# A new order of the tail, and LoRA A of the next chunk behind the second half of down

### Which function is being tuned?

```python
def lora_add(base, inp, A, B):                      # A, B chosen by itok, one for each 32 rows
    t = einsum('bri,bni->bnr', A[itok], inp)
    return base + einsum('bor,bnr->bno', B[itok], t) * 0.5
gate = lora_add(x @ W_gate.T, x, A_gate, B_gate)    # 512 -> 1376
up   = lora_add(x @ W_up.T,   x, A_up,   B_up)
act  = silu(gate) * up
y    = lora_add(act @ W_down.T, act, A_down, B_down)  # 1376 -> 512

def activation_quant(x): scale = 127 / clip(max|x| of the row, 1e-5); return clip(round(x*scale), -128, 127) / scale
def weight_quant(w):     scale = 1 / clip(mean|w|, 1e-5);             return clip(round(w*scale), -1, 1) / scale
g = activation_quant(y) @ weight_quant(w_gate).T
u = activation_quant(y) @ weight_quant(w_up).T
h = square(relu(g)) * u
out = x + activation_quant(h) @ weight_quant(w_down).T
```

### Which lines change?

In the loop, LoRA A of chunk i+1 stands behind the second half of down instead of ahead of it; the first pair of a chunk does all its dense products, then waits for the LoRA operands, then does its LoRA products; VectorE writes an output between the two rows' scales. At the end, blocks 0 to 2 of the tail move into the last chunk's body, around its down products, and its two FFN downs go to another pair of banks; the banks of the blocks are taken in turns of three; down of row 0 stands behind block 11 (before: 10), that of row 1 behind the last block (before: 13); the last row is turned before row 4's down (before: after it), and outputs and relus are ordered to match.

```diff
@@ -144,7 +144,7 @@
         yq = rbuf
         relu = rbuf
 
-        tail_relu_to = [gact[:, n].rearrange("p a n -> p (a n)") for n in range(2)] + [rbuf[:, 0]]
+        tail_relu_to = [gact[:, n].rearrange("p a n -> p (a n)") for n in (1, 0)] + [rbuf[:, 0]]
         q = sb("q", [P, TILES, H], BF16)
         qT = sb("qT", [P, TILES, KH, P], BF16)
         qT_kept = [sb(f"qT_kept{n}", [P, TILES, KH, P], BF16) for n in range(KEPT)]
@@ -412,10 +412,10 @@
 
         TAIL = [(n, t) for n in (0, 1, None) for t in range(FSTEPS)]
         TAIL_ROWS = [(n, row) for n in (0, 1, None) for row in range(TILES)]
-        TAIL_DOWN = {10: 0, 13: 1}
+        TAIL_DOWN = {11: 0}
         TBANKS = 3
-        TAIL_DOWN_TO = [ps_t, ps_x, ps_t, ps_x, ps_g[0], ps_u[0]]
-        TAIL_BANK = [banks[3 if t == 1 else 1 if t == 2 else (0, 2, 1)[t % TBANKS]] for t in range(len(TAIL))]
+        TAIL_DOWN_TO = [ps_t, ps_x, ps_t, ps_g[0], ps_o[0], ps_o[1]]
+        TAIL_BANK = [banks[(t - 1) % TBANKS if t else 3] for t in range(len(TAIL))]
         CUT = 8 * P
         FFNS = NCH - 1 - KEPT
         FBASE = FSTEPS * FFNS
@@ -894,8 +894,6 @@
                 pe.matmul(ps_t[:, 0:3], ones, wsum3[:, :], start=True, stop=True).then_inc(s_wtot, 1)
 
             def gate_up(i, fresh=False):
-                pe.wait_ge(s_bgu, 16 * SLOT * (i + 1))
-                pe.wait_ge(s_tst, 16 * (i - 1))
                 for at, (kind, n, bank) in enumerate(STEPS):
                     before = [step for step in STEPS[:at] if step[2] == bank]
                     if before:
@@ -904,7 +902,11 @@
                         pe.wait_ge(s_y, TILES * (i - 2 - KEPT) + bank + 1)
                     elif bank == 2:
                         pe.wait_ge(s_yr, TILES * i)
-                    if fresh and at == 0:
+                    if at == 0:
+                        if not fresh:
+                            dense_pair(n, bank)
+                        pe.wait_ge(s_bgu, 16 * SLOT * (i + 1))
+                        pe.wait_ge(s_tst, 16 * (i - 1))
                         lora_pair(n, bank)
                     elif kind == "p":
                         gate_up_pair(n, bank)
@@ -968,9 +970,21 @@
                                    start=(k == 0), stop=(k == KF - 1))
                 mm.then_inc(s_e, 1)
 
-            def ffn_down(i, s):
+            def ffn_down(i, s, to=ps_u):
                 pe.wait_ge(s_qhT[s], 16 * i)
-                down_rows(ps_u[s], qhT[:, s])
+                down_rows(to[s], qhT[:, s])
+
+            def tail_step(t):
+                kept, n = TAIL[t]
+                if t == 1:
+                    pe.wait_ge(s_tstd, NCH)
+                elif t == TBANKS:
+                    pe.wait_ge(s_yr, TILES * NCH)
+                elif t > TBANKS:
+                    pe.wait_ge(s_h, FBASE + t - TBANKS + 1)
+                if kept is None and n == 0:
+                    pe.wait_ge(s_qT, 16 * TILES * NCH)
+                ffn_block(n, TAIL_BANK[t], qT if kept is None else qT_kept[kept])
 
             def body(i, fresh=False, last=False):
                 beside = not isinstance(i, int) or i > KEPT
@@ -991,15 +1005,27 @@
                     dense_half(1, 1, 1)
                     return
                 lora_a_down(i, ps_g[0], beside)
-                if beside:
+                if not beside:
+                    lora_a(i + 1)
+                elif last:
                     taken(i, "f", FSTEPS - 1)
-                if not last:
+                    tail_step(0)
+                down(i, 1)
+                if last:
+                    tail_step(1)
+                elif beside:
+
+                    taken(i, "f", FSTEPS - 1)
                     lora_a(i + 1)
-                down(i, 1)
                 if fresh:
                     pe.wait_ge(s_w3, NP)
                 down_lora(i)
-                if beside:
+                if last:
+                    pe.wait_ge(s_h, FBASE + 1)
+                    ffn_down(i - KEPT, 0, banks[3])
+                    tail_step(2)
+                    ffn_down(i - KEPT, 1, banks[3])
+                elif beside:
                     ffn_down(i - KEPT, 0)
                     ffn_down(i - KEPT, 1)
                 else:
@@ -1013,14 +1039,6 @@
             with pe.Fori(2 + KEPT, LAST) as i:
                 body(i)
             body(LAST, last=True)
-
-            def tail_step(t):
-                kept, n = TAIL[t]
-                if t >= TBANKS:
-                    pe.wait_ge(s_h, FBASE + t - TBANKS + 1)
-                if kept is None and n == 0:
-                    pe.wait_ge(s_qT, 16 * TILES * NCH)
-                ffn_block(n, TAIL_BANK[t], qT if kept is None else qT_kept[kept])
 
             def tail_turn(banks_to):
                 pe.wait_ge(s_idb, 16)
@@ -1035,26 +1053,22 @@
             def tail_down(n):
                 kept, row = TAIL_ROWS[n]
                 pe.wait_ge(s_qhT_tail[n], 16 if n < TAIL_N - 1 else 2)
-                if n in (2, 3):
+                if n < 3:
                     pe.wait_ge(s_y, RBASE + n - 1)
-                elif n >= 4:
+                elif n == 3:
+                    pe.wait_ge(s_h, FBASE + len(TAIL) - 1)
+                else:
                     pe.wait_ge(s_h, FBASE + len(TAIL) - NBLK + 1)
                 down_rows(TAIL_DOWN_TO[n], tail_qhT_of(kept)[:, row])
 
-            pe.wait_ge(s_y, RBASE - 1)
-            tail_step(0)
-            tail_step(1)
-            pe.wait_ge(s_y, RBASE)
-            tail_step(2)
-            tail_step(3)
-            pe.wait_ge(s_yr, TILES * NCH)
-            for t in range(4, len(TAIL)):
+            for t in range(TBANKS, len(TAIL)):
                 tail_step(t)
                 if t in TAIL_DOWN:
                     tail_down(TAIL_DOWN[t])
-            for n in range(2, TAIL_N - 1):
+            for n in range(1, 4):
                 tail_down(n)
             tail_turn(banks[1])
+            tail_down(4)
             tail_down(5)
 
         @block.scalar
@@ -1302,8 +1316,10 @@
                 act.wait_ge(s_f, FBASE + t + 1)
                 if t == 0:
                     act.wait_ge(s_alo, PAIRS * NCH)
+                elif t == 1:
+                    act.wait_ge(s_tstd, NCH)
                 elif t == 2:
-                    act.wait_ge(s_q, TILES * NCH)
+                    act.wait_ge(s_q, TILES * LAST + 1)
                 elif t >= TBANKS:
                     act.wait_ge(s_h, FBASE + t - TBANKS + 1)
                 r = tail_relu_to[t % TBANKS][:, 0:c1 - c0]
@@ -1329,10 +1345,11 @@
                 nc.scalar.copy(to[:, 8:KF - 1].rearrange("p k n -> p (k n)"), src[1][:, 0:(KF - 9) * P])
                 nc.scalar.copy(to[0:FL, KF - 1], src[1][0:FL, (KF - 9) * P:(KF - 8) * P]).then_inc(done, 1)
 
+            tail_relu(0)
+            tail_relu(1)
             y_round(LAST, 0)
-            tail_relu(0)
             y_round(LAST, 1)
-            for t in range(1, len(TAIL)):
+            for t in range(2, len(TAIL)):
                 tail_relu(t)
                 if t % NBLK == 1 and t > NBLK:
                     tail_round(t // NBLK - 1)
@@ -1629,17 +1646,16 @@
                 h_scale(TILES * done + 1, FSTEPS * (done + 1), hbuf[:, 1], 1)
                 qh_store(TILES * done + 1, qh[:, 1], hbuf[:, 1], None if fresh else (s_qhT[1], 16 * done))
                 t_d_lanes(i)
-                if not last:
-                    t_gu_rows(i + 1, 0)
-                    t_gu_rows(i + 1, 1)
-                    d_scale(i, 0)
-                    d_scale(i, 1)
+                if last:
+                    return
+                t_gu_rows(i + 1, 0)
+                t_gu_rows(i + 1, 1)
+                d_scale(i, 0)
                 output(TILES * done, ps_u[0], 0, xres[:, 0], (s_xres, 16 * TILES * (done + 1)))
-                if not last:
-                    q_store(i, 0)
+                d_scale(i, 1)
+                q_store(i, 0)
                 output(TILES * done + 1, ps_u[1], 1, xres[:, 1], (s_xres, 16 * TILES * (done + 1)))
-                if not last:
-                    q_store(i, 1)
+                q_store(i, 1)
 
             split_x(0)
             for n in range(8):
@@ -1707,14 +1723,16 @@
                 output(RBASE + n, TAIL_DOWN_TO[n], tail_column(kept, row), tail_xres_of(kept)[:, row],
                        (s_xres_kept, 16 * TILES * KEPT) if kept is not None else (s_xres, 16 * TILES * (FFNS + 1)))
 
+            tail_h(0)
             d_scale(LAST, 0)
             d_scale(LAST, 1)
+            tail_h(1)
+            output(RBASE - 2, ps_t, 0, xres[:, 0], (s_xres, 16 * TILES * FFNS))
             q_store(LAST, 0)
             tail_hunit()
-            tail_h(0)
+            tail_h(2)
+            output(RBASE - 1, ps_x, 1, xres[:, 1], (s_xres, 16 * TILES * FFNS))
             q_store(LAST, 1)
-            tail_h(1)
-            tail_h(2)
             tail_scale(0)
             for n in range(1, TAIL_N - 1):
                 for t in range(NBLK * n, NBLK * n + NBLK):
@@ -1726,7 +1744,6 @@
```

(3 more changed lines are left out.)

### What does the profiler show before the change?

How to read it: one execution, slowest core, us unless ns; L and a number is a source line. 1 busy time by engine, 2 the same in 40 slices (tenths; PEclk the granted TensorE clock), 3 DMA queues, 4 the chain that set the end, 5 groups by cost and what they waited for, 6 DMA issues and landing times.

```text
span 1020.1 us, 25627 instructions
## 1 busy us (share of the span) xinstructions
PE 997.9 (98%) x9851; PEld 691.8 (68%) x9907; DVE 623.4 (61%) x1485; ACT 373.9 (37%) x503; POOL 141.4 (14%) x104
## 2 busy tenths in 40 slices
PE   8899999999999999999999999999999999999997
PEld 7767777758577685866848677585776858668443
DVE  6866557773837648375583746738376483753586
ACT  4527455523415133241431514234151332413274
POOL 1313020201101011110101101011010111101050
PEclk9999999999999999999999999999999999999999
DMA  9989969555454444643446344554544446440333
GB/s 303 326 280 282 264 192 235 151 133 146 131 133 146 111 117 132 160 144 94 107 144 174 118 103 134 137 145 129 130 146 114 117 132 160 144 99 18 83 70 104
DMA packets 159949, 152.62 MB, mean 150 GB/s; under 512 B 80257, under 2 KB 127490, under 8 KB 157986
## 3 DMA queue, kind: packets, MB, share of 16 engines
q1 hardware_dynamic: 143186, 128.10, 46.2%
q10 hardware_dynamic: 16720, 23.93, 7.3%
HBM read 86.28 MB, written 8.39 MB: 93 GB/s over the span
## 4 chain that ended last, share of the span: by engine, by line
PE 89%; DVE 4%; DMA 2%; ACT 2%; issue 1%; SPq 1%; POOL 0%; ACTq 0%; DVEq 0%
PE ps_o L662 10%; PE ps_o L663 10%; PE ps_o L664 10%; PE ps_u L967 6%; PE ps_g L662 5%; PE ps_g L663 5%; PE ps_g L664 5%; PE ps_u L663 5%; PE ps_u L664 5%; PE ps_u L662 5%; PE ps_u L801 5%; PE ps_g L799 4%; PE ps_o L801 1%; PE ps_g L711 1%; PE ps_u L711 1%
## 5 line engine op out<-in xcount | busy, mean ns | idle before, releaser
L1752 POOL TENSOR_TENSOR act_area<-gact,act_area 128x512 f16<-128x512 f32 x96 | 121.9, 1270 | 818.6 <-DVE act_area L1472 818.6
L1468 DVE SCALAR_TENSOR_TENSOR gact<-ps_u,gact 128x512 f32<-128x512 f32 x62 | 42.8, 690 | 173.4 <-ACT gact L1157 173.4
L662 PE MATMUL ps_g<-x_hi,w_gu_hi 128*128 128x256 f16 x496 | 135.3, 273 | 0.5 <-DVE gact L1468 0.5
L664 PE MATMUL ps_g<-x_hi,w_gu_lo 128*128 128x256 f16 x496 | 135.2, 273 | 0.0
L663 PE MATMUL ps_g<-x_lo,w_gu_hi 128*128 128x256 f16 x496 | 135.2, 273 | 0.0
L662 PE MATMUL ps_o<-wd_both,act_area 128*128 128x512 f16 (+1 forms) x352 | 133.7, 380 | 0.0
L664 PE MATMUL ps_o<-wd_both,act_area 128*128 128x512 f16 (+1 forms) x352 | 133.4, 379 | 0.0
L663 PE MATMUL ps_o<-wd_both,act_area 128*128 128x512 f16 (+1 forms) x352 | 133.3, 379 | 0.0
L662 PE MATMUL ps_u<-x_hi,w_gu_hi 128*128 128x256 f16 x488 | 133.1, 273 | 0.0
L664 PE MATMUL ps_u<-x_hi,w_gu_lo 128*128 128x256 f16 x488 | 133.0, 273 | 0.0
L663 PE MATMUL ps_u<-x_lo,w_gu_hi 128*128 128x256 f16 x488 | 133.0, 273 | 0.0
(11 more groups left out here) (271 smaller groups left out, 1957.5 us busy)
## 6 DMA issues: line engine op xcount, KB each, us to landing
b_raw<-in_b_all SPq DMA_DIRECT2D x120, 204.0 KB, 3.8
b_gu<-b_hi SPq DMA_DIRECT2D x30, 688.0 KB, 5.3
qhT_area<-in_a_d_all SPq DMA_DIRECT2D x128, 88.0 KB, 2.2
b_gu<-b_lo SPq DMA_DIRECT2D x15, 688.0 KB, 7.6
x_stage<-in_xc SPq DMA_DIRECT2D x15, 512.0 KB, 3.4
xres<-in_x SPq DMA_DIRECT2D x28, 256.0 KB, 2.7
out<-xres SPq DMA_DIRECT2D x28, 256.0 KB, 2.5
x_stage<-in_a_gu_all SPq DMA_DIRECT2D x104, 64.0 KB, 2.5
```

What stands on the lines that cost most here:

```text
L662: pe.matmul(psum_out, l_hi, r_hi, start=first, stop=False)
L664: return pe.matmul(psum_out, l_lo, r_hi, start=False, stop=last)
L1468: made = v.scalar_tensor_tensor(out=gate, in0=up, scalar=gate_unscale * ACT_SCALE, in1=gate, op0=ALU.mult, op1=ALU.mult)
L1752: nc.gpsimd.tensor_tensor(act_lo[0:M, 2 * p:2 * p + n].rearrange("p a n -> p (a n)"), gact[0:M, p % 2, 0:n].rearrange("p a n -> p (a n)"), ...
```

### How long did it take before?

| | before |
|---|---|
| median of 3 runs | 1022.79 us (1022.74 to 1026.12) |
| profiled execution | 1021.93 us, span 1020.1 us, granted clock 0.998 |
| TensorE (PE) busy | 997.9 us, 98% of the span |
| VectorE (DVE) busy | 623.4 us, 61% |
| ScalarE (ACT) busy | 373.9 us, 37% |
| GpSimd (POOL) busy | 141.4 us, 14% |
| chain that ended last | PE 89%, DVE 4%, DMA 2%, ACT 2%, issue 1% |

### Faster or slower?

The kernel now needs 0.72% less time.

The kernel after takes 1015.18 us (median of 6 runs, 1014.71 to 1019.14); the kernel before took 1023.56 us in the same comparison (median of 6, 1020.41 to 1026.39). The ratio is 0.9928, 95% interval 0.9906 to 0.9951, so the change wins 0.7%. The profiled execution took 1014.71 us with a span of 1012.9 us, against 1020.1 us before: 7.2 us less.

What follows compares the result with a forecast made beforehand. TensorE was taken to bound the kernel almost everywhere. With the loop at zero and 4.5 us of tail waits less perhaps 0.2 of new ones, 1022.8 - 4.3 = 1018.5 us was forecast, range 1016.6 to 1021.3.

Steps and rivals of the forecast that it cites:

- What bounds the kernel: Almost everywhere: TensorE is the limit, busy 60.68 of 61.00 us in a loop chunk, with the same matmuls after the change.
- The three waits of the tail: Tail, TensorE: 1.5 us for row 4's transpose, 1.4 for ScalarE's copies, 1.2 for row 0's transpose; mostly removed by reordering.
- Blocks brought forward so that VectorE runs ahead: Tail: two blocks move beside the last down half, where VectorE has room; it was nearly full, 9.13 of 10.00 us.
- the 0.4 us of waits for VectorE's block products: Tail: TensorE's wait for VectorE's block products, 0.4 us, counted within the 4.5 us of idle time to win.
- I count the loop as zero: Loop chunks: no gain counted; LoRA A's products come about 1 us later on VectorE, later output and scales have slack.
- The bound beside it, at most 0.3 us a chunk: Loop: with TensorE busy 60.68 of 61.00 us and the same matmuls, a chunk can win at most 0.3 us.
- The same step in the tail: Tail: TensorE's work is unchanged, so the gain is idle time alone, 4.5 us less perhaps 0.2 of new small waits.
- The danger named, a late LoRA A that makes chunks wait: Loop: some eleven chunks each wait 0.6 us, giving 1025.1 us; chance of slower by over 0.5% 0.04.

### Why the prediction missed its range

The main cause of the gain is the order of the last products of the tail: row 1's down behind the last block and the last row turned ahead of row 4's down. Put alone into the kernel before, this shortens the end of the kernel (from the first LoRA A product of down in the last chunk to the end of the span) from 65.57 to 62.45 us, 3.1 of the 7.2 us between the profiled spans, and its timed ratio to the kernel before is 0.9959 (0.9945 to 0.9973). The two moves in it were not tried apart.

- **What bounds the kernel: right.** TensorE was called the limit nearly everywhere, and what was won are delays between its matmuls; their number is the same (9851 and 9850 recorded).
- **The three waits of the tail: right, place by place.** It was said that the turn ahead of row 4's down removes the 1.5 us wait for a transpose and the 1.4 us for ScalarE's copies; with the end order alone both were gone. It was said that row 0's down one block later hides 1.2 us; it gave 1.2 us (62.45 to 61.22 us), and moving it back in the kernel after cost 1.2 us (60.78 to 62.01). The tail gave 4.8 us where 4.3 were forecast.
- **Blocks brought forward so that VectorE runs ahead: a small part.** They were named first, but gave 0.4 us (61.22 to 60.78, with the change of banks that goes with them), and the 0.4 us of waits for VectorE's block products, which the forecast took as won, became one of 0.6 us. The end order took its 3.1 us without them. VectorE did not drop out of the account either: in the kernel before it had rounded the last row 2.5 us ahead of its turn on TensorE, in the kernel after 0.15 us ahead, and the turn starts about 0.05 us late for it. Behind the change, the last row's rounding and TensorE's downs end together.
- **The step that failed: "I count the loop as zero".** The loop gave 0.17 us in each of twelve chunks, 2.0 us. With the loop's part of the change alone the twelve chunks took 741.39 us instead of 743.41. The reasoning took TensorE's idle time for all that can be won, and there it was right that none would go: idle time in the twelve chunks was 3.8 us before and after. The 2.0 us came out of the time drawn as busy (739.58 to 737.58 us), from the joints, where a run of matmuls of one shape follows one of another. The four joints at the edges of LoRA A and of down took 1.00 us a chunk before and 0.83 after, start to start. About a third of the difference goes with four semaphore waits passed between narrow products: with these waits moved and the order kept, a chunk took 61.90 us instead of 61.95. The rest goes with one change of the array's columns less, which is read from the rows and was not tried by itself.
- **The bound beside it, at most 0.3 us a chunk: kept by luck.** 0.17 us lies below it, but the bound was TensorE's idle time, and none of the gain came from that.
- **The same step in the tail.** The forecast held that the gain is the idle time alone, 4.5 us less 0.2 of new waits. At the end of the kernel 4.8 us were won, and 1.0 of them came out of busy time (57.36 to 56.40 us); the idle time gave 3.8.
- **The danger named, a late LoRA A that makes chunks wait: not there.** With LoRA A late and the dense products not put in front, the twelve chunks took 741.38 us, with no wait for the transposed rows.
- **What is left.** 4.8 + 2.0 us make 6.8 of the 7.2 us between the profiled spans; 0.4 us is the start of the kernel, which varied from profile to profile by 5.2 us, longest where TensorE's granted clock in it was lowest (0.98 against 1.00), and can't be put down to the change. The timed difference of the medians, 8.4 us, is larger than the 7.2 us between the profiles and holds this scatter too; its interval is 0.5 to 0.9%. So 1018.5 us was forecast and 1015.18 measured, 1.4 us under the range's lower end of 1016.6 us; the loop's 2.0 us is more than that.

The Trainium skill, "Perfetto Trace Analysis", section "Tensor Engine Instruction (MATMUL, LD_WEIGHTS)", says that the end of a matmul in the profile is estimated from its size, not observed. The trace agrees: 0.38 us is drawn for a matmul of 512 columns, while one starts every 0.22 us.

### What carries over to other kernels?

When one engine is the limit and its busy share is near 100%, compare the starts of its instructions at every change of kind before calling a stretch full; delays shorter than the drawn length of a matmul hide there, and a loop multiplies them. At the end of a kernel, keep independent products back (here whole downs) and put them behind the long chains of scale, rounding and transpose, and start the piece whose result another engine has to copy before the piece that covers the copy. And compare stretches between two marks, not spans, when the start of the kernel scatters by more than the effect.

### What did the runs show of the hardware?

- The loop repeats within 0.05 us in twelve chunks from run to run (743.40, 743.41 and 743.44 us for the old loop, 741.38 to 741.39 for the new one), while the start up to chunk 3 took between 210.74 and 215.94 us with the same code nearly throughout. TensorE's granted clock in the start was 0.98 in the two longest and 1.00 in three of the short ones.
- Four semaphore waits, none of which TensorE is listed as waiting for, passed between two runs of narrow matmuls cost 0.07 us (joint of 0.23 against 0.16 us). Ahead of LoRA A of down, behind wide matmuls, the same waits added nothing to a joint of 0.31 us, and two waits between LoRA A and down's LoRA products left that joint at 0.06 us.
- From a run of 512-column matmuls to narrow ones the first start came 0.31 us after the last, where the normal step is 0.22; from narrow products of 64 columns of the array to others of that width (LoRA A to down's LoRA products) it took 0.06 us, and from 32 columns to 64, with no wait between them, 0.16 us.
- The turn of the last row started 0.15 us after the end of the VectorE pass that it waits for, with the end order alone and in the kernel after, and no wait is listed for it.
